# Attention scores from two float32r parts a factor, two heads side by side in the array's rows

## Chip, core and metric
The kernel runs on one core of one Trainium2 chip. The metric is the device time of one execution in microseconds (us), with the median of several runs.

## What is computed
Two transformer layers run over x of shape (2, 1024, 256), with 16 heads of 16 elements. The first has adaptive layer norm, a key and query mask and an MLP; the second has attention and norms only. All is float32. Cut to what matters here:

```python
def layer0(x, c, mask):                       # conditional block with MLP
    shift1, scale1, gate1, shift2, scale2, gate2 = split(silu(c) @ ada_w.T + ada_b, 6)
    q, k, v = heads(modulate(layernorm(x), shift1, scale1) @ qkv_w.T + qkv_b)
    s = q @ k.T * 16 ** -0.5                  # (2, 16, 1024, 1024)
    s = where(mask_q & mask_k, s, -1e9)
    x = x + gate1 * (softmax(s) @ v @ proj_w.T + proj_b)
    h = modulate(layernorm(x), shift2, scale2)
    return x + gate2 * (gelu(h @ fc1_w.T + fc1_b) @ fc2_w.T + fc2_b)

def layer1(x, w):                             # no mask, no MLP
    q, k, v = heads(sln(x, w) @ Wqkv.T + bqkv)
    h1 = (softmax(q @ k.T) / 16) @ v @ Wp.T + bp + x
    return sln(h1, w) + h1
```

## The kernel before
The work is a list of events that `schedule()` writes; each engine walks the list in order and does its own part, so the list sets the order on every queue. There are four units (layer times batch element), each with 8 items: 4 groups of 4 heads (`HG`) times 2 halves of 512 queries. An item has 8 steps, one per block of 128 keys.

*Scores.* A float32 factor is split into three bf16 parts. `split` (L861 to L864 on DVE for two jobs, L1047 to L1050 on POOL for 30) rounds, subtracts, rounds, subtracts; SP stores the parts to `q_parts` and `k_parts` (L427), and `load_group` (L451, L454) brings them back stacked in 96 rows of the slot tiles `qs` and `ks`, such that one matmul sums the six products that count (`BLOCKS = (3, 2, 1)`). Row 96 carries the mask (L459, L461, loaded when the mask changes); rows 97 to 99 of `ks` are ones and of `qs` the three parts of the negated row maximum.

*A step on PE.* Four `st` matmuls (L568: transposed scores, 128 keys by 512 queries, 100 rows) alternate with four `smax` matmuls (L550: scores of 128 queries by 512 keys, 97 rows) that belong to steps 13 ahead (`LEAD`). Then side work (`extra`), then `pv` (L583): four heads in four 32-column strips of the array, float32, into the bank `acc`. DVE reduces each `smax` bank to a maximum (L881). After 32 of them it negates the maxima (`neg`, L888), POOL splits them (L1059 to L1062), PE transposes them (`mrow`, L557), ACT copies them (L683) and SP puts them into three rows of `qs` (L470). ACT takes the exponential of each `st` bank into `prob` (L692). PE may run ahead through seven banks, which all these results take in turn (`wait_bank`).

*Side work.* qkv of the next unit (L531 with `qf` on ACT L676 or DVE L850), v (L539), transposes (L521, L592, L600), projection (L609), fc1 (L621; ACT, POOL and ACT again make the tanh, DVE L938 the gelu) and fc2 (L631). `gi` holds the cube for the tanh, `vq` the validity of the queries. A prologue makes the norm, qkv and parts of unit 0, then 13 steps of maxima alone with unit 1's qkv beside them; the last 13 to 14 steps of unit 3 make no maxima.

The line that sets a step's order is this:

```python
plan += [st[0], *sm[0], st[1], *sm[1], st[2], *sm[2], st[3], *sm[3], *extra]
```

Of the kernel before, what the change touches and what calls it, by code (L numbers as in the profile page):

```python
# [19 lines left out]
HG = 4  # L20
# [36 lines left out]
def schedule():  # L57
# [76 lines left out]
    for u in range(UNITS):  # L134
# [16 lines left out]
        for i in range(ITEMS):  # L151
            for s in range(KT):
# [11 lines left out]
                plan += [st[0], *sm[0], st[1], *sm[1], st[2], *sm[2], st[3], *sm[3], *extra]  # L164
# [43 lines left out]
def build(nc, x, cT, mask, adaT, WgT, WbT, qkvT0, qkvT1, projT0, projT1, fc1T, fc2T, cols, rows, out):  # L208
# [18 lines left out]

    q_parts = nc.dram_tensor("q_parts", (2, 3, QH, C, QW), BF16, kind="Internal").ap()
    k_parts = nc.dram_tensor("k_parts", (2, 3, C, N), BF16, kind="Internal").ap()

    mask_rows = nc.dram_tensor("mask_rows", (3, 2, N), BF16, kind="Internal").ap()

    with ExitStack() as ctx:
# [24 lines left out]
        mpart = sb("mpart", [P, 2, 3, HG * TQ], BF16)  # L258
        mrow = sb("mrow", [3 * HG * TQ, 2, P], BF16)
# [34 lines left out]
        mk = otok[:, :, :].rearrange("p t c -> p (t c)").bitcast(BF16)[0:3, 0:2 * N].rearrange("p (s n) -> p s n", s=2)  # L294
# [100 lines left out]
        def _(sp):  # L395
            def load_x(b, th):
# [20 lines left out]
            def store_parts(u, j):  # L417
# [9 lines left out]
                sp.dma_start(dst.rearrange("r c n -> c r n"), parts[:, (n - 1) % 2, :, :]).then_inc(stored[(n - 1) % 2], 16)  # L427

            def load_group(u, g):
# [8 lines left out]
                if n < SLOTS:  # L438
                    sp.wait_ge(ones_done[n], 1)
# [16 lines left out]
                if new_mask(u, g):
                    m = kind(u)
                    for qh in range(QH):
                        sp.dma_start(qs[s][ROW_MASK:ROW_MASK + 1, qh, :, :],  # L459
                                     mask_rows[m:m + 1, 0:1, qh * QW:(qh + 1) * QW].to_broadcast([1, HG, QW])).then_inc(loaded[s], 16)  # L460
                    sp.dma_start(ks[s][ROW_MASK:ROW_MASK + 1, :, :],  # L461
                                 mask_rows[m:m + 1, 1:2, :].to_broadcast([1, HG, N])).then_inc(loaded[s], 16)
# [183 lines left out]
        def _(act):  # L646
# [494 lines left out]
```

## Time and profile before

| what | us |
|---|---|
| median of 3 runs | 1082.79 |
| lowest and highest run | 1082.76, 1089.21 |
| profiled execution, first to last instruction (its span; its own time is not given apart) | 1085.9 |

The profile is of one execution of the core. PE is TensorE's matmuls, PEld its weight loads, DVE VectorE, ACT ScalarE, POOL GpSimd, SP the queue that issues most DMAs. A float32 matmul shows as two records, a bf16 one as one. Record ends are modelled and overlap, so the starts tell the pace. Times in the rows are us from the span's start.

### The profile page before, as it was taken

Reading aid. Unit: us, or ns where it says so; the run is one execution under the profiler, and the core shown is the slowest. Engines: PE = TensorE matmul, PEld = TensorE weight load, DVE = VectorE, ACT = ScalarE, POOL = GpSimd, SP = SyncE. Lnnn points to the kernel's source line nnn. Section 1 sums busy time; section 2 is a strip of 40 time slices with the busy share of each in tenths; the row PEclk is TensorE's granted clock in tenths of the full one; section 3 lists DMA queues with packets and bytes.
Section 4 is the critical chain, followed back from the end, with each engine's and each line's share of the span. In section 5 each row is a group of like instructions: output and inputs, shape, how many; then the busy total and the mean of one; then the engine's idle time right before and its main releaser. Section 6 shows DMA issues by size and latency. Waiting matters only on the chain.

```text
span 1085.9 us, 16212 instructions
## 1 busy us (share of the span) xinstructions
PE 1029.0 (95%) x5392; PEld 437.9 (40%) x5392; DVE 823.9 (76%) x1543; ACT 659.6 (61%) x1314; POOL 277.1 (26%) x422
## 2 busy tenths in 40 slices
PE   5787999999999999998899999999998999999995
PEld 3542333333444554553234445554432443323332
DVE  5689888888788666676577976667766889998825
ACT  1012677777567667665566585677555666677782
POOL 6784400000004123115700141223264001100002
PEclk9898999999999999998999999999998999999998
DMA  7525640024120300001723003000017030300001
GB/s 262 132 88 117 145 101 2 1 52 69 27 34 2 59 2 1 1 1 44 157 36 60 1 2 59 2 1 1 15 59 160 2 59 21 65 16 2 1 2 39
DMA packets 31700, 51.56 MB, mean 47 GB/s; under 512 B 6929, under 2 KB 25435, under 8 KB 29954
## 3 DMA queue, kind: packets, MB, share of 16 engines
q1 hardware_dynamic: 30910, 48.81, 20.0%
q10 hardware_dynamic: 708, 1.72, 0.4%
q8 instruction: 43, 0.70, 0.3%
q14 instruction: 39, 0.32, 0.1%
HBM read 35.43 MB, written 14.69 MB: 46 GB/s over the span
## 4 chain that ended last, share of the span: by engine, by line
PE 76%; DVE 8%; POOL 5%; issue 5%; DMA 4%; SPq 2%; ACT 0%; POOLq 0%; DVEq 0%
PE acc L583 20%; PE bank L568 19%; PE bank L550 17%; PE bank L621 5%; PE bank L631 5%; DVE mx L881 4%; PE bank L531 2%; PE bank L539 2%; PE bank L609 2%; DVE xn L839 2%; POOL parts L1050 1%; POOL qf L1048 1%; DMA ks<-mask_rows 1%; PE bank L592 1%; SPq L451 1%
## 5 line engine op out<-in xcount | busy, mean ns | idle before, releaser
L881 DVE TENSOR_REDUCE mx<-bank 128x1 f32<-128x512 f32 x1024 | 636.0, 683 | 139.6 <-PE bank L550 138.2
L692 ACT ACTIVATE prob<-bank 128x512 f32<-128x512 f32 x1024 | 530.1, 605 | 193.5 <-PE bank L568 193.2
L550 PE MATMUL bank<-ks,qs 97*128 97x512 bf16 x1024 | 390.9, 387 | 13.0 <-DMA ks<-mask_rows 9.3
L568 PE MATMUL bank<-qs,ks 100*128 100x512 bf16 x1024 | 388.1, 385 | 3.3 <-DMA qs<-mrow 2.3
L583 PE MATMUL acc<-prob,va 128*17 128x512 f32 x2048 | 272.5, 604 | 0.5 <-ACT prob L692 0.5
L568 PEld LDWEIGHTS bank<-qs,ks 100*128 100x128 bf16 x1024 | 99.4, 98 | 319.9 <-issue 106.8
L550 PEld LDWEIGHTS bank<-ks,qs 97*128 97x128 bf16 x1024 | 101.6, 99 | 114.5 <-DMA ks<-mask_rows 10.0
L1059 POOL TENSOR_SCALAR mpart<-negm 128x16 bf16<-128x16 f32 x32 | 7.0, 217 | 393.7 <-DVE negm L888 393.7
L583 PEld LDWEIGHTS acc<-prob,va 128*17 128x17 f32 x2048 | 34.0, 95 | 83.6 <-ACT prob L692 61.3
L531 PE MATMUL bank<-hT,wqkv 128*128 128x512 f32 x128 | 62.7, 631 | 3.9 <-ACT hT L666 2.8
L1082 POOL TENSOR_SCALAR gi<-gi 128x512 f32<-128x512 f32 x32 | 19.9, 621 | 179.1 <-ACT ge L721 179.1
L699 ACT ACTIVATE oraw<-acc 128x512 f32<-128x512 f32 x32 | 19.2, 599 | 73.5 <-PE acc L583 73.5
L621 PE MATMUL bank<-hT,wfc 128*128 128x256 f32 x256 | 60.9, 380 | 0.6 <-DVE mx L881 0.6
L631 PE MATMUL bank<-wfc,ge 128*128 128x256 f32 x256 | 56.9, 380 | 0.0
L676 ACT ACTIVATE qf<-bank,col 128x512 f32<-128x512 f32 x24 | 16.5, 687 | 64.5 <-PE bank L531 42.4
L621 PEld LDWEIGHTS bank<-hT,wfc 128*128 128x128 f32 x256 | 47.8, 189 | 11.5 <-DVE mx L881 3.4
L631 PEld LDWEIGHTS bank<-wfc,ge 128*128 128x128 f32 x256 | 48.1, 190 | 8.2 <-DVE mx L881 1.7
L720 ACT ACTIVATE gi<-bank,col 128x256 f32<-128x256 f32 x64 | 30.4, 475 | 26.6 <-PE bank L621 26.6
L917 DVE TENSOR_TENSOR tmp<-bank,gate 128x256 f32<-128x256 f32 x32 | 13.4, 420 | 37.2 <-PE bank L631 37.2
L1083 POOL TENSOR_TENSOR gi<-gi,ge 128x512 f32<-128x512 f32 x32 | 40.7, 1273 | 2.7
L531 PEld LDWEIGHTS bank<-hT,wqkv 128*128 128x128 f32 x128 | 25.1, 200 | 31.4 <-issue 27.0
L1048 POOL TENSOR_TENSOR qf<-qf,parts 128x512 f32<-128x512 f32 x30 | 35.1, 1168 | 2.5
(93 smaller groups left out, 688.9 us busy)
## 6 DMA issues: line engine op xcount, KB each, us to landing
q_parts<-parts SPq DMA_DIRECT2D x16, 384.0 KB, 2.5
k_parts<-parts SPq DMA_DIRECT2D x16, 384.0 KB, 2.6
qs<-q_parts SPq DMA_DIRECT2D x32, 192.0 KB
ks<-k_parts SPq DMA_DIRECT2D x16, 384.0 KB
qs<-q_parts SPq DMA_DIRECT2D x32, 128.0 KB
ks<-k_parts SPq DMA_DIRECT2D x16, 256.0 KB
xs<-in_x SPq DMA_DIRECT2D x4, 512.0 KB, 10.8
qs<-q_parts SPq DMA_DIRECT2D x32, 64.0 KB
```

What stands on the lines that cost most here:

```text
L531: mm = pe.matmul(bank_[:, :], wqkv[u // B][:, k, side * C + cc * P:side * C + (cc + 1) * P], hT[:, k, th * 512:(th + 1) * 512], start=(k = ...
L539: mm = pe.matmul(bank_[:, 0:C], hT[:, k, t * P:(t + 1) * P], wqkv[u // B][:, k, 2 * C:3 * C], start=(k == 0), stop=(k == CC - 1))
L550: pe.matmul(wait_bank(pe, e)[:, :], qs[s][0:ROW_MAX, i % 2, h, qt * P:(qt + 1) * P], ks[s][0:ROW_MAX, h, kh * 512:(kh + 1) * 512], start=T ...
L568: pe.matmul(wait_bank(pe, e)[:, :], ks[sl][0:ROWS, h, s * P:(s + 1) * P], qs[sl][0:ROWS, i % 2, h, :], start=True, stop=True).then_inc(st_ ...
L583: mm = pe.matmul(acc[h * CW:h * CW + VW, :], va[:, s, (i // 2) * HG + h, :], prob[:, (n - 1) % 2, h, :], start=(s == 0), stop=(s == KT - 1 ...
L621: mm = pe.matmul(bank_[:, f * BW:(f + 1) * BW], wfc1[:, k, c0:c0 + P], hT[:, k, tb * BW:(tb + 1) * BW], start=(k == 0), stop=(k == CC - 1))
L631: mm = pe.matmul(bank_[:, 0:C], ge[:, f, t * P:(t + 1) * P], wfc2[:, f, :], start=(f == 0), stop=(f == FC - 1))
L692: act.activation(prob[:, step % 2, h, :], bank_of(e)[:, :], ACT.Exp).then_inc(exp_done, 1)
L720: act.activation(gi[:, (n - 1) % 2, k, :], bank_[:, k * BW:(k + 1) * BW], ACT.Square, bias=b_)
L881: dve.tensor_reduce(mx[:, item(u, i) % 2, m // 2, m % 2:m % 2 + 1], bank_of(e)[:, :], AX.X, ALU.max).then_inc(mx_out, 1)
L1048: link(pool.tensor_tensor(f, f, parts[:, k, 0, :], ALU.subtract))
L1083: pool.tensor_tensor(g, g, ge[:, 2 * f2:2 * f2 + 2, :], ALU.mult).then_inc(cube_done, 1)
```

## The change
Each factor is split into two float32r parts instead of three bf16 ones; three products count (`BLOCKS = (2, 1)`), which takes 48 rows, with the mask in row 48 and two rows for the maxima after it: 51 rows of 64. Heads 0 and 1 of a group lie in rows 0 to 63 of the slot tiles, heads 2 and 3 in rows 64 to 127. The order within a step and the order of the maxima are such that each score matmul lies in the other half than the one ahead of it. Tile sizes in bytes stay; DRAM copies become float32; `vq` moves into `gi`, the bf16 identity goes, and `mrow` transposes in float32.

```diff
-BLOCKS = (3, 2, 1)
+HALF = 64
+PARTS = 2
+BLOCKS = (2, 1)
 ROW_MASK = sum(BLOCKS) * HD
 ROW_MAX = ROW_MASK + 1
-ROWS = ROW_MAX + 3
+ROWS = ROW_MAX + PARTS
+ROW_ONES = 32
+TILES = P // HALF
+PAIRS = HG // TILES
...
-                plan += [st[0], *sm[0], st[1], *sm[1], st[2], *sm[2], st[3], *sm[3], *extra]
+                plan += [st[0], *sm[0], *sm[1], st[1], st[2], *sm[2], *sm[3], st[3], *extra]
...
-        parts = sb("parts", [P, 2, 3, 512], BF16)
-        qs = [sb(f"qs{i}", [P, QH, HG, QW], BF16) for i in range(SLOTS)]
-        ks = [sb(f"ks{i}", [P, HG, N], BF16) for i in range(SLOTS)]
+        parts = sb("parts", [P, 2, PARTS, 512], F32R)
+        qs = [sb(f"qs{i}", [P, QH, PAIRS, QW], F32R) for i in range(SLOTS)]
+        ks = [sb(f"ks{i}", [P, PAIRS, N], F32R) for i in range(SLOTS)]
...
-                r0 = 0
-                for r, w in enumerate(BLOCKS):
-
-                    for qh in range(QH):
-                        q = q_parts[u % 2, r:r + 1, qh, group, :].rearrange("r (d h) n -> d r (h n)", d=HD)
-                        sp.dma_start(qs[s][r0:r0 + w * HD, qh, :, :].rearrange("p h n -> p (h n)"),
-                                     q.to_broadcast([HD, w, HG * QW])).then_inc(loaded[s], 16)
+                for tile in range(TILES):
+                    r0 = tile * HALF
+                    for part, w in enumerate(BLOCKS):
+
+                        for qh in range(QH):
+                            q = q_parts[u % 2, part:part + 1, qh, group, :].rearrange("r (d t h) n -> t d r (h n)", d=HD, t=TILES)[tile]
+                            sp.dma_start(qd[s][r0:r0 + w * HD, qh, :, :].rearrange("p h n -> p (h n)"),
+                                         q.to_broadcast([HD, w, PAIRS * QW])).then_inc(loaded[s], 16)
...
-                for part in range(3):
-                    sp.dma_start(qs[s][ROW_MAX + part:ROW_MAX + part + 1, qh, :, :].rearrange("o h q -> o (h q)"),
-                                 mrow[part * HG * TQ:(part + 1) * HG * TQ, k, :]).then_inc(mrow_in[k], 16)
+                for n in range(TILES * PARTS):
+                    row_ = n // PARTS * HALF + ROW_MAX + n % PARTS
+                    sp.dma_start(qd[s][row_:row_ + 1, qh, :, :].rearrange("o h q -> o (h q)"),
+                                 mrow[n * PAIRS * TQ:(n + 1) * PAIRS * TQ, k, :]).then_inc(mrow_in[k], 16)
...
-                h, qt, kh = m // 8, m // 2 % 4, m % 2
+                h, qt, kh, tile = m // 16, m // 4 % 4, m // 2 % 2, 1 - m % 2
+                rows_ = slice(tile * HALF, tile * HALF + ROW_MAX)
...
-                pe.matmul(wait_bank(pe, e)[:, :], qs[s][0:ROW_MAX, i % 2, h, qt * P:(qt + 1) * P], ks[s][0:ROW_MAX, h, kh * 512:(kh + 1) * 512],
+                pe.matmul(wait_bank(pe, e)[:, :], qs[s][rows_, i % 2, h, qt * P:(qt + 1) * P], ks[s][rows_, h, kh * 512:(kh + 1) * 512],
...
-                _, u, i, s, h = e
-                n = counts[e]
+                _, u, i, s, n4 = e
+                h, tile = n4 // TILES, n4 % TILES
+                rows_ = slice(tile * HALF, tile * HALF + ROWS)
...
-                pe.matmul(wait_bank(pe, e)[:, :], ks[sl][0:ROWS, h, s * P:(s + 1) * P], qs[sl][0:ROWS, i % 2, h, :],
+                pe.matmul(wait_bank(pe, e)[:, :], ks[sl][rows_, h, s * P:(s + 1) * P], qs[sl][rows_, i % 2, h, :],
...
                 link(pool.tensor_scalar(parts[:, k, 0, :], f, 1.0, 0.0, ALU.mult, ALU.add))
-                link(pool.tensor_tensor(f, f, parts[:, k, 0, :], ALU.subtract))
-                link(pool.tensor_scalar(parts[:, k, 1, :], f, 1.0, 0.0, ALU.mult, ALU.add))
-                pool.tensor_tensor(parts[:, k, 2, :], f, parts[:, k, 1, :], ALU.subtract).then_inc(parts_done[k], 1)
+                pool.tensor_tensor(parts[:, k, 1, :], f, parts[:, k, 0, :], ALU.subtract).then_inc(parts_done[k], 1)
...
```

The first place is on PE, a step with the transpose of the maxima in unit 0; `bank<-qs,ks` is `st`, `bank<-ks,qs` is `smax`, `acc<-prob,va` is PV; the number behind `bank` is the bank's, behind `qs` and `ks` the slot's. Before:

```order
L568 MATMUL bank3<-qs1,ks1 128x512
L550 MATMUL bank4<-ks2,qs2 128x512
L568 MATMUL bank5<-qs1,ks1 128x512
L550 MATMUL bank6<-ks2,qs2 128x512
L568 MATMUL bank0<-qs1,ks1 128x512
L550 MATMUL bank1<-ks2,qs2 128x512
L568 MATMUL bank2<-qs1,ks1 128x512
L550 MATMUL bank3<-ks2,qs2 128x512
L557 MATMUL bank4<-idb,mpart 48x128
L583 MATMUL acc<-prob,va 17x512 x4
```

and now:

```order
L583 MATMUL bank3<-qs1,ks1 128x512
L564 MATMUL bank4<-ks2,qs2 128x512
L564 MATMUL bank5<-ks2,qs2 128x512
L583 MATMUL bank6<-qs1,ks1 128x512
L583 MATMUL bank0<-qs1,ks1 128x512
L564 MATMUL bank1<-ks2,qs2 128x512
L564 MATMUL bank2<-ks2,qs2 128x512
L583 MATMUL bank3<-qs1,ks1 128x512
L571 MATMUL bank4<-idf,mpart 32x128
L598 MATMUL acc<-prob,va 17x512 x4
```

As many score matmuls stand ahead of the transpose and of PV; the two kinds now come in the order one, two, two, two, one, which with the halves given to each makes every neighbour lie in the other half.

The second is SP's queue, the load of the first group into slot 0, with its mask rows. Before:

```order
L451 DMA qs0<-q_parts 48x1x2048 x2
L454 DMA ks0<-k_parts 48x1x4096
L451 DMA qs0<-q_parts 32x1x2048 x2
L454 DMA ks0<-k_parts 32x1x4096
L451 DMA qs0<-q_parts 16x2048 x2
L454 DMA ks0<-k_parts 16x4096
L459 DMA qs0<-mask_rows 1x4x512 x2
L461 DMA ks0<-mask_rows 1x4x1024
```

and now:

```order
L463 DMA qs0<-q_parts 32x1x1024 x2
L466 DMA ks0<-k_parts 32x1x2048
L463 DMA qs0<-q_parts 16x1024 x2
L466 DMA ks0<-k_parts 16x2048
L471 DMA qs0<-mask_rows 1x2x512 x2
L473 DMA ks0<-mask_rows 1x2x1024
L463 DMA qs0<-q_parts 32x1x1024 x2
L466 DMA ks0<-k_parts 32x1x2048
```

The last two rows begin the second half of the partitions, which repeats the six rows above it. The load's 12 DMAs have become 18, each with half as many heads in it, and what stands behind them in the queue comes after six more.

## Rows read from the trace of the kernel before

**Rows 1.** The page, costliest groups (line engine op, shapes, count | busy, mean ns | idle before).
```profile
L881 DVE TENSOR_REDUCE mx<-bank 128x1 f32<-128x512 f32 x1024 | 636.0, 683 | 139.6 <-PE bank L550 138.2
L692 ACT ACTIVATE prob<-bank 128x512 f32<-128x512 f32 x1024 | 530.1, 605 | 193.5 <-PE bank L568 193.2
...
L583 PE MATMUL acc<-prob,va 128*17 128x512 f32 x2048 | 272.5, 604 | 0.5 <-ACT prob L692 0.5
L568 PEld LDWEIGHTS bank<-qs,ks 100*128 100x128 bf16 x1024 | 99.4, 98 | 319.9 <-issue 106.8
...
L631 PEld LDWEIGHTS bank<-wfc,ge 128*128 128x128 f32 x256 | 48.1, 190 | 8.2 <-DVE mx L881 1.7
```

**Rows 2.** Busy time by stage: stretch, length, PE, PEld, DVE, ACT, POOL, clock, DMA, GB/s.
```profile
0.00:98.50 98.50, 71.96 (x245) 40.32 (x245) 73.32 (x151) 13.05 (x19) 72.00 (x82) 0.90 0.49 149
98.50:295.40 196.90, 196.44 (x1096) 66.17 (x1096) 172.25 (x298) 137.46 (x271) 17.80 (x48) 0.99 0.30 59
295.40:584.70 289.30, 280.74 (x1468) 130.56 (x1464) 206.08 (x384) 183.64 (x372) 82.04 (x120) 0.98 0.17 34
873.80:1031.50 157.70, 156.37 (x885) 53.57 (x882) 143.50 (x265) 110.04 (x217) 13.81 (x36) 1.00 0.14 28
1031.50:1063.40 31.90, 31.74 (x194) 10.67 (x197) 10.60 (x29) 26.85 (x55) 5.14 (x10) 1.00 0.01 2
```

**Rows 3.** Timeline of PE in a plain step of unit 0 (start us, us, engine line op).
```profile
257.41 0.39 PE L568 MATMUL bank<-qs,ks 100*128 100x512 bf16 x1
257.63 0.38 PE L550 MATMUL bank<-ks,qs 97*128 97x512 bf16 x1
...
258.95 0.38 PE L550 MATMUL bank<-ks,qs 97*128 97x512 bf16 x1
259.26 1.05 PE L583 MATMUL acc<-prob,va 128*17 128x512 f32 x8
260.24 0.39 PE L568 MATMUL bank<-qs,ks 100*128 100x512 bf16 x1
```

**Rows 4.** Timeline of DVE, maxima alone in the prologue and in plain steps.
```profile
87.74 14.65 DVE L881 TENSOR_REDUCE mx<-bank 128x1 f32<-128x512 f32 x24
...
263.72 2.48 DVE L881 TENSOR_REDUCE mx<-bank 128x1 f32<-128x512 f32 x4 [0.35 <-PE bank L550]
```

**Rows 5.** Busy time by item: one of unit 0, then items of unit 1.
```profile
244.50:267.80 23.30, 23.30 (x138) 7.30 (x141) 20.67 (x37) 17.17 (x36) 0.85 (x4) 1.00 0.50 78
298.20:332.30 34.10, 33.52 (x194) 15.95 (x197) 30.24 (x65) 19.68 (x39) 5.21 (x10) 1.00 0.17 29
332.30:484.40 152.10, 150.86 (x805) 78.82 (x804) 104.60 (x196) 104.78 (x222) 39.32 (x56) 1.00 0.07 12
484.40:528.50 44.10, 40.78 (x174) 15.16 (x173) 27.31 (x49) 23.75 (x43) 24.01 (x32) 0.92 0.17 55
528.50:587.50 59.00, 55.58 (x300) 20.63 (x299) 43.94 (x77) 35.43 (x69) 13.51 (x23) 0.97 0.42 79
```

**Rows 6.** Chain of waits, the MLP of one item (start us, us, what).
```profile
364.04 6.97 PE bank L631 x32
...
373.84 1.73 PE bank L621 x8
```

**Rows 7.** Timeline of PE, transposes of the normed rows.
```profile
620.52 1.09 PE L521 MATMUL bank<-idf,xn 128*128 128x128 f32 x8
```

**Rows 8.** Chain of waits, splits and load ahead of unit 2.
```profile
519.32 1.18 POOL qf L1048
...
526.76 0.57 SPq L451
...
533.44 5.97 DMA ks<-mask_rows
```

**Rows 9.** Timeline of PE where that load is waited for.
```profile
539.46 0.39 PE L550 MATMUL bank<-ks,qs 97*128 97x512 bf16 x1 [3.42 <-DMA ks<-mask_rows]
```

**Rows 10.** Busy time and granted clock (third number from the end) after a wait.
```profile
98.80:103.10 4.30, 4.22 (x12) 1.61 (x13) 4.02 (x7) 3.00 (x6) 0.00 (x0) 0.61 1.03 184
```

More of the change, by code:

```diff
@@ L10 @@
 F32 = mybir.dt.float32
+F32R = mybir.dt.float32r
 BF16 = mybir.dt.bfloat16
@@ L362, in loads @@
             before = loads(*divmod(n - SLOTS, GROUPS)) if n >= SLOTS else 0
-            return before + (QH + 1) * (len(BLOCKS) + (1 if new_mask(u, g) else 0))
+            return before + TILES * (QH + 1) * (len(BLOCKS) + (1 if new_mask(u, g) else 0))
         def item(u, i):
@@ L395, in _ @@
         def _(sp):
+            qd = [q[:, :, :, :].bitcast(F32) for q in qs]
+            kd = [k[:, :, :].bitcast(F32) for k in ks]
             def load_x(b, th):
@@ L456, in load_group @@
[L456 to L462, printed above, removed]
+                for tile in range(TILES):
[5 more added lines that the diff above has]
+                                         q.to_broadcast([HD, w, PAIRS * QW])).then_inc(loaded[s], 16)
+                        k = k_parts[u % 2, 0:w, group, :].rearrange("r (d t h) n -> t d r (h n)", d=HD, t=TILES)[tile]
+                        sp.dma_start(kd[s][r0:r0 + w * HD, :, :].rearrange("p h n -> p (h n)"), k).then_inc(loaded[s], 16)
+                        r0 += w * HD
+                    if new_mask(u, g):
+                        m = kind(u)
+                        for qh in range(QH):
+                            sp.dma_start(qd[s][r0:r0 + 1, qh, :, :],
+                                         mask_rows[m:m + 1, 0:1, qh * QW:(qh + 1) * QW].to_broadcast([1, PAIRS, QW])).then_inc(loaded[s], 16)
+                        sp.dma_start(kd[s][r0:r0 + 1, :, :],
+                                     mask_rows[m:m + 1, 1:2, :].to_broadcast([1, PAIRS, N])).then_inc(loaded[s], 16)
@@ L681, in mrow_ @@
                 if k >= 2:
-                    act.wait_ge(mrow_in[k % 2], 48 * (k // 2))
-                act.activation(mrow[:, k % 2, :], bank_[0:3 * HG * TQ, 0:P], ACT.Identity).then_inc(job_act, 1)
+                    act.wait_ge(mrow_in[k % 2], 16 * TILES * PARTS * (k // 2))
+                act.activation(mrow[:, k % 2, :], bank_[0:PARTS * HG * TQ, 0:P], ACT.Identity).then_inc(job_act, 1)
             def st(e):
-                _, u, i, s, h = e
+                _, u, i, s, n4 = e
+                h = n4 % TILES * PAIRS + n4 // TILES
                 n = counts[e]
@@ L880, in smax @@
                 dve.wait_ge(mx_full, n)
-                dve.tensor_reduce(mx[:, item(u, i) % 2, m // 2, m % 2:m % 2 + 1], bank_of(e)[:, :], AX.X, ALU.max).then_inc(mx_out, 1)
+                h, qt, kh = (1 - m % 2) * PAIRS + m // 16, m // 4 % 4, m // 2 % 2
+                dve.tensor_reduce(mx[:, item(u, i) % 2, h * TQ + qt, kh:kh + 1], bank_of(e)[:, :], AX.X, ALU.max).then_inc(mx_out, 1)
             def neg(e):
@@ L1000, in _, with fill @@
             pool.wait_ge(mask_filled, 2)
-            pool.memset(ks[0][ROW_MASK:ROWS, :, :], 1.0).then_inc(ones_done[0], 1)
-            pool.wait_ge(ones_done[0], 1)
+            def fill(s):
+                for tile in range(TILES):
+                    pool.memset(ks[s][tile * HALF + ROW_ONES:(tile + 1) * HALF, :, :].bitcast(F32), 1.0).then_inc(ones_done[s], 1)
+                    pool.wait_ge(ones_done[s], tile + 1)
+            fill(0)
             def ones(s):
```

47 lines of the change are left out of this document (18 added, 29 removed).

## The prediction
> **What bounds the kernel now.** I read the page's costliest groups first [rows 1]: 1024 maxima on VectorE (DVE), 1024 exponentials on ScalarE (ACT), and DVE waits 138.2 us for PE under the maxima. Then I cut the span at the attention blocks. Rows 2 are, in order: the prologue, the attention of unit 0, of unit 1 (unit 2 reads alike), unit 3 while maxima are still made, and unit 3 without them; the 22.5 us from 1063.40 to the end are the tail. PE is busy 196.44 of 196.90, 280.74 of 289.30 and 156.37 of 157.70 us in the attention stages. Since busy matmul time is partly modelled, the next view has to confirm it. DVE follows with 172.25, 206.08 and 143.50 us; ACT stays lower [rows 2].
>
> That view is a plain step of unit 0 in the timeline [rows 3]. Score matmuls start every 0.22 us (257.41, 257.63, up to the eighth at 258.95), the PV group at 259.26 and the next score matmul at 260.24: 2.83 us a step. Eight scores take 1.75 us; 0.1 us passes between the end of the last one's stream and PV; PV with what is behind it takes 0.98 us. DVE needs 2.48 us for the step's four maxima, then waits 0.35 us for PE [rows 4]. Where nothing holds it, it made 24 in 14.65 us, 0.61 each [rows 4]. So PE ends last by 0.35 us and DVE is the next engine. An item of eight plain steps takes 23.30 us, with 20.67 us of DVE and 17.17 of ACT [rows 5].
>
> **The change on PE.** Both kinds of score now contract 51 or 49 rows, in rows 0 to 63 or 64 to 127 of the array, and the sequence alternates between the halves. If neighbours run side by side, a pair costs what one costs now. That needs two things that no row shows for scores. First, overlap. The PV group bears it out for the array's columns: eight float32 records of 604 ns each [rows 1] are through in 0.98 us [rows 3]. Outside PV, eight such records of half as many columns take 1.73 us [rows 6], so eight of 512 columns in a row would take 3.5 us. Second, float32r at bf16's rate: between 0.22 us for 512 columns (bf16 now) and 0.87 us (float32: two records of 0.43). A pair thus costs between 0.22 us and, without overlap at float32's rate, 1.7 us. Weights of four bytes load slower, 190 ns against 98 [rows 1]; but eight transposing records, each with its own 128 columns of such weights, are through in 1.09 us [rows 7], under 0.14 us each with the last one's end in it, so two loads about fit under one pair. I take 0.22 us a pair, by the rows nearest in kind (bf16 scores and packed PV): 0.87 us of scores a step for 1.75.
>
> Two pages of the Trainium skill bear on this. *FP8 and Floating Point Precision* says that the reduced mode reads four-byte floats, truncates them to 22 bits and needs no four passes as true float32 does; by that a float32r score costs 0.22 us. *TensorE: Matmul & The Clock Gate* (Part 3, packing small matmuls) says that four row tiles gained 3.07 times and not four; an estimate from that page is 0.28 us a pair, and a sum near 1004 us. No row here shows either.
>
> Small additions on PE: the 0.1 us between scores and PV stay [rows 3], and where fc1, fc2, transposes or v stand between (about 110 steps) there may be a second such gap, 11 us in all, since these use the whole array. The 32 transposes of the maxima become float32, 0.1 us more each.
>
> *TensorEngine Tiling (Array Packing)*, "Key Properties", says that a change of tiling mode drains the engine, which speaks against this change in just those steps. By that rule the second gap is there, by the rows alone it may be nothing: 11 us of PE time between the two, of which DVE hides half.
>
> **What is late next.** In a plain step PE then has 0.87 + 0.98 + 0.2 = 2.1 us, ACT 4 x 0.52 = 2.1 [rows 1], DVE 2.48. DVE sets the time if it gets its banks. With seven of them PE issues a step's third maximum once the previous step's fourth is reduced, so DVE holds about 3.4 reductions (2.1 us) when PE turns to PV. PV takes 1.2 us with its gaps, and the next maxima are ready 0.4 us after: 0.5 us to spare, which the oT transposes of one step in eight use up.
>
> Stage by stage, as before and as I take it:
> - Prologue, 98.50: see the loads below; 94.5.
> - Unit 0, 196.90: DVE's 172.25, plus 0.3 us lost per item: 174.6.
> - Unit 1, first item, 34.10: PE's 33.52 less 7.0 falls under DVE's 30.24 [rows 5]; 31.
> - Unit 1, the four items with the MLP, 152.10 [rows 5], 38.0 each. The fc2 pair takes 6.97 us of PE and stays, as each fc1 does, 1.73 [rows 6]; but the steps between are bound by ACT: 104.78 / 4 = 26.2 us an item, 22 of it ahead of the last tanh (two steps of exponentials come after). Then follow one step's maxima and the last gelu on DVE, 3 us, the fc2 pair, 6.97, and PV, 1.1: 33 us. The middle items take 37.2 now, so 4.2 less in each of four: 135.3.
> - Fifth item, 44.10, of which PE is busy 40.78 [rows 5]: DVE's xn, for which PE waits, is left alone by the change; 3 less, 41.
> - Items six and seven, 59.00, with DVE 43.94 [rows 5] and 3.42 us of waiting for a load [rows 9]: 44 + 4 + 2 = 50. Unit 1 in all 257.3, unit 2 likewise.
> - Unit 3, 157.70, with DVE 143.50: 148.5. Its last 31.90 us make no maxima and keep ACT and PE equally busy: 31.5. Tail 22.5, unchanged.
>
> **The loads.** Splitting a factor goes from four operations to two: a float32 subtraction of 1.17 us [rows 8] and a rounding of about half that leave POOL's chain, 1.9 us a split with the gaps. A store carries 512 KB for 384. A group's load carries the same 1536 KB, in 12 DMAs for 9 (18 for 12 with a mask). SP issues one in 0.6 us, so the last leaves 3 to 4 us later. But today's last one is issued at 533.44, 6.7 us after the first at 526.76, and lands 5.97 us later [rows 8], behind the data of the others. I take the load as bound by its data: nothing to 3 us more, against 3.9 saved by two splits ahead of it. PE's time up to the load shrinks by 4 us as well, so the wait grows from 3.42 to about 4, as used above. If the issue is not hidden it costs up to 3 us at each of two unit starts. In the prologue splits and load give about 3 us and POOL's lead over the maxima 1; its 52 maxima are at DVE's pace already [rows 4]. The max rows leave in 4 DMAs for 3, four steps (10 us) ahead of their use, and the fills of ones, the identity that is gone and vq's new place are beside other work; the fills cost up to 3.5 us once if they are not.
>
> Sum: 94.5 + 174.6 + 257.3 + 257.3 + 148.5 + 31.5 + 22.5 = 986.2 against the profiled span of 1085.9, 99.7 less. That span stands 3.1 us above the median of the runs, 1082.79, so the forecast is 1082.8 - 99.7 = **983 us**.
>
> **Rivals.**
> - *Pairs overlap poorly, 0.32 us (chance 0.13).* Each half waits for its own slow weights, 190 ns for 98 [rows 1]. A plain step on PE is then 4 x 0.32 + 1.2 = 2.5 us, level with DVE, and the ring of banks costs tenths: unit 0 181, units 1 and 2 269 each, unit 3 185, with the ends as above 1021, by the median 1018 us. Rows 7 speak against it.
> - *The change doesn't do what it says (0.12).* The halves don't overlap at 0.22, or do at 0.43 each. Scores cost 1.75 us a step as now, PE bounds everything, gaps and transposes add 14 us, splits give 4 back: 1093 us. For it: no row shows row tiles or float32r. Against it: how well columns overlap in PV.
> - *Slower (0.05).* Float32r streams 512 columns in 0.43 us, as a float32 record does, and the halves don't overlap. Each of 243 steps with both kinds of score has 3.4 us of them for 1.75: 406 us more, near 1490. It is slower than now from 0.44 us a pair upward.
> - *The clock (0.02).* After a wait the granted clock averaged 0.61 of full [rows 10], so part of that stretch ran at 1.2 GHz. If a PE that is busy three quarters of the time fell to 1.2 GHz in a quarter of the stretches, a step there would take 3.7 us for 2.6: about 40 more, 1023 us. Today it is 1.00 wherever PE is full [rows 5].
>
> **How the numbers follow.** Forecast 0.68. With the poor overlap and the clock it makes 0.83, and reaches from 955 (the MLP items bound by PE's sum, 31 each, and the fifth item following PE: 28 less) to 1045 (poor overlap and each load's 3 us, the second gaps unhidden); 1093 and 1490 stay outside, 0.17. Under 1% (11 us) a change can't be told from none here. Faster by over 1%: 0.68 + 0.13, less 0.01, = 0.80. The case at 1093 lies on the edge of 1%: 0.08 same, 0.04 slower. With the slow case and 0.03 for what I don't see, slower is 0.12.
>
> **What would show it.** Score matmuls starting in twos under 0.05 us apart, with 0.22 us from two to two; DVE near full in unit 0 and PV groups 2.5 us apart; DVE's wait for PE well under 138.2 us; an MLP item at 33 us; unit 3's end unchanged. It is wrong if the starts of a pair are 0.2 apart or more, if a plain step stays at 2.8 us, or if a reduction takes longer than 0.62 us while two banks are written.

## The result, and where the time went

The changed kernel takes 1047.99 us (median of 4 runs, 1046.60 to 1049.78) against 1082.87 for the kernel before, a ratio of 0.966 (95% interval 0.964 to 0.969): 35 us faster, where 100 were forecast, and 3 us outside the range of 955 to 1045. Its profiled span is 1044.6 us. The page's costliest groups, after the change (columns as in [rows 1]):

```profile
L896 DVE TENSOR_REDUCE mx<-bank 128x1 f32<-128x512 f32 x1024 | 634.0, 681 | 109.6 <-PE bank L564 103.2
...
L583 PEld LDWEIGHTS bank<-qs,ks 51*128 51x128 f32 x1024 | 168.8, 187 | 323.6 <-DVE mx L896 122.0
```

The maxima cost what they did. VectorE (DVE) still waits 103.2 us for the scores (138.2 before [rows 1]): it did not become the bound. The weights of a score load in 187 ns, 98 before. Busy time by stage, cut at the same places of the program as [rows 2] (prologue, units 0, 1 and 3 with maxima, unit 3 without):

```profile
0.00:93.70 93.70, 75.11 (x249) 42.20 (x249) 65.31 (x146) 13.59 (x20) 48.45 (x54) 0.90 0.56 186
93.70:283.50 189.80, 188.66 (x1102) 79.12 (x1102) 172.05 (x299) 136.80 (x271) 14.46 (x32) 0.96 0.25 59
283.50:561.60 278.10, 269.93 (x1476) 138.80 (x1472) 202.53 (x384) 183.12 (x372) 65.61 (x88) 1.00 0.16 39
839.50:991.70 152.20, 149.54 (x888) 62.63 (x884) 143.18 (x265) 110.22 (x217) 11.27 (x24) 0.99 0.14 29
991.70:1023.10 31.40, 28.98 (x195) 10.56 (x198) 10.32 (x28) 26.39 (x55) 4.72 (x8) 1.00 0.01 2
```

Both ends came out as forecast (prologue 93.7 for 94.5, last stage 31.4 for 31.5, tail 21.5 for 22.5). The miss lies in the stages with both kinds of score: unit 0 15.2 us over its forecast, units 1 and 2 20.8 and 20.6, unit 3 3.7. A plain step of unit 0, in the timeline of all engines with shapes kept apart (start us, us, engine line op, count, idle before):

```profile
254.40 0.50 PE L583 MATMUL bank<-qs,ks 51*128 51x512 f32 x1
...
254.41 0.73 PE L564 MATMUL bank<-ks,qs 49*128 49x512 f32 x2
...
254.75 0.63 PE L583 MATMUL bank<-qs,ks 51*128 51x512 f32 x2
...
254.94 2.06 ACT L708 ACTIVATE prob<-bank 128x512 f32<-128x512 f32 x4 [0.53 <-PE bank L583]
254.99 0.63 PE L564 MATMUL bank<-ks,qs 49*128 49x512 f32 x2
255.59 0.18 PEld L583 LDWEIGHTS bank<-qs,ks 51*128 51x128 f32 x1 [0.42 <-ACT prob L708]
255.59 0.50 PE L583 MATMUL bank<-qs,ks 51*128 51x512 f32 x1
256.01 0.13 PEld L598 LDWEIGHTS acc<-prob,va 128*17 128x17 f32 x8 [0.25 <-ACT prob L708]
...
257.00 0.18 PEld L583 LDWEIGHTS bank<-qs,ks 51*128 51x128 f32 x1 [0.85 <-DVE mx L896]
```

The reader is to see three things. First, float32r is one record a score, and pairs do run side by side: st0 and sm0 both start at 254.40, the next pair 0.34 us later and the third 0.24 after that. Second, the last score, st3, does not: its partner sm3 is under way while st3 starts alone at 255.59, and its weights were held for ScalarE's exponential (ACT prob). That is the exponential of st0 of the same step, begun at 254.94 (the four merged in that row follow one another); st3 is the eighth fill of a step on a ring of seven banks, so it needs the bank that st0 took 1.19 us before. Third, 0.43 us pass from st3 to the product PV and 0.98 from PV to the next step: 2.60 us a step for 2.83 [rows 3], with DVE at 2.48. The waits of the score weights for ACT over the span, before and after:

```profile
PEld bank L568 <- ACT prob L692: 31.5, 37, 0.9
```

```profile
PEld bank L583 <- ACT prob L708: 95.0, 228, 0.9
```

(us, times, longest us). 37 such waits became 228, over the 256 steps.

Where other work stands in the step almost nothing was gained. A step with one fc1 of unit 1, before and after, in PE's timeline:

```profile
376.92 0.39 PE L568 MATMUL bank<-qs,ks 100*128 100x512 bf16 x1
...
378.46 0.38 PE L550 MATMUL bank<-ks,qs 97*128 97x512 bf16 x1
378.67 1.89 PE L621 MATMUL bank<-hT,wfc 128*128 128x256 f32 x8
380.50 1.05 PE L583 MATMUL acc<-prob,va 128*17 128x512 f32 x8
```

```profile
364.94 0.49 PE L583 MATMUL bank<-qs,ks 51*128 51x512 f32 x1
...
366.12 0.49 PE L583 MATMUL bank<-qs,ks 51*128 51x512 f32 x1
366.54 1.99 PE L636 MATMUL bank<-hT,wfc 128*128 128x256 f32 x8
368.47 1.05 PE L598 MATMUL acc<-prob,va 128*17 128x512 f32 x8
```

From the first score to fc1 it was 1.75 us and is 1.60: 1.18 until st3 has its bank, and 0.42 from st3 to fc1, where 0.21 passed before. From fc1 to PV it is 1.93 for 1.83. So 0.05 us is left of a gain that should have been 0.9.

In units 1 and 2 the gain sits elsewhere, in the items whose q and k parts are split for the next unit. Busy time by item (a plain item of unit 0; then of unit 1 the four items with the MLP, the fifth, and items six and seven, counted from 0 as in the prediction and in [rows 5]):

```profile
126.10:147.70 21.60, 21.53 (x135) 8.74 (x134) 20.57 (x36) 17.07 (x35) 5.94 (x11) 1.00 0.60 190
...
320.40:472.30 151.90, 148.33 (x812) 84.04 (x808) 104.50 (x196) 104.56 (x222) 37.65 (x48) 1.00 0.06 12
472.30:510.50 38.20, 37.06 (x178) 15.35 (x174) 24.37 (x49) 23.44 (x44) 13.93 (x18) 1.00 0.33 104
510.50:564.40 53.90, 51.45 (x300) 22.44 (x292) 43.20 (x77) 35.17 (x69) 9.23 (x15) 1.00 0.33 77
```

The plain item fell from 23.30 to 21.60, the MLP items only from 152.10 to 151.90, the fifth from 44.10 to 38.20 and the last two from 59.00 to 53.90 [rows 5]. Three things show for the latter two. First, GpSimd (POOL) takes two operations a split. Of the last pair of splits that the first load of unit 2 needs, these are the first operation and the last:

```profile
500.70 0.62 POOL L1063 TENSOR_SCALAR parts<-qf 128x512 fp32r<-128x512 f32 x1 [5.11 <-ACT qf L691]
...
503.35 1.28 POOL L1064 TENSOR_TENSOR parts<-qf,parts 128x512 fp32r<-128x512 f32 x1
```

The pair takes 3.9 us, where it ran from 518.61 to 526.21, 7.6 us, before. The load's first DMA follows it in both kernels (505.18 now, 526.76 before [rows 8]), and the load is now waited for 0.41 us, not 3.42 [rows 9]:

```profile
518.12 0.50 PE L564 MATMUL bank<-ks,qs 49*128 49x512 f32 x2 [0.41 <-DMA ks<-mask_rows]
```

Second, the four normalisations of the fifth item (xn, on DVE), for which the transposes wait, are no longer stretched by a POOL that is splitting: first before, then after.

```profile
495.51 4.03 DVE L839 TENSOR_SCALAR xn<-xs,mv,rstd 128x256 f32<-128x256 f32 x4
```

```profile
483.06 1.38 DVE L855 TENSOR_SCALAR xn<-xs,mv,rstd 128x256 f32<-128x256 f32 x4
```

Third, the clock. Before the change PE waited 3.32 us for that xn, and what came behind ran slower:

```profile
500.19 1.97 PE L521 MATMUL bank<-idf,xn 128*128 128x128 f32 x8 [3.32 <-DVE mx L881]
502.09 1.91 PE L583 MATMUL acc<-prob,va 128*17 128x512 f32 x8
```

This PV group took 1.91 us for the 1.05 of [rows 3], which is TensorE at 1.2 GHz instead of 2.4. The granted clock of the fifth item was 0.92 of full and that of the last two 0.97 [rows 5]; after the change, where PE waits 1.06 us for xn, both are 1.00.

### The profile page after: what moved, and what is told of

It reads as the page before. It is cut to its first block, busy times and chain, and to the rows that moved or that the text cites. A ratio compares the mean times of both kernels' runs of the same rounds, so it can differ in the third digit from the quotient of the medians.

```text
span 1044.6 us, 16257 instructions
## 1 busy us (share of the span) xinstructions
PE 992.5 (95%) x5424; PEld 477.6 (46%) x5424; DVE 807.6 (77%) x1539; ACT 658.5 (63%) x1314; POOL 214.4 (21%) x300
## 4 chain that ended last, share of the span: by engine, by line
PE 66%; DVE 14%; issue 7%; ACT 4%; SPq 4%; POOL 3%; DMA 2%; POOLq 0%; ACTq 0%; DVEq 0%
PE acc L598 17%; PE bank L583 17%; DVE mx L896 10%; PE bank L564 8%; PE bank L636 6%; PE bank L646 5%; PE bank L544 4%; PE bank L552 2%; ACT prob L708 2%; PE bank L624 2%; PE bank L607 1%; SPq L463 1%; PE bank L534 1%; POOL gi L1095 1%; PE bank L526 1%
## 5 line engine op out<-in xcount | busy, mean ns | idle before, releaser
L896 DVE TENSOR_REDUCE mx<-bank 128x1 f32<-128x512 f32 x1024 | 634.0, 681 | 109.6 <-PE bank L564 103.2
L583 PE MATMUL bank<-qs,ks 51*128 51x512 f32 x1024 | 370.1, 450 | 5.8 <-DMA qs<-mrow 1.6
L564 PE MATMUL bank<-ks,qs 49*128 49x512 f32 x1024 | 316.6, 442 | 9.8 <-DMA ks<-mask_rows 5.4
L583 PEld LDWEIGHTS bank<-qs,ks 51*128 51x128 f32 x1024 | 168.8, 187 | 323.6 <-DVE mx L896 122.0
L598 PE MATMUL acc<-prob,va 128*17 128x512 f32 x2048 | 278.6, 604 | 2.4 <-ACT prob L708 2.4
L564 PEld LDWEIGHTS bank<-ks,qs 49*128 49x128 f32 x1024 | 154.4, 189 | 49.4 <-DVE mx L896 15.5
L1073 POOL TENSOR_SCALAR mpart<-negm 128x16 fp32r<-128x16 f32 x32 | 7.0, 220 | 385.9 <-DVE negm L903 385.9
L598 PEld LDWEIGHTS acc<-prob,va 128*17 128x17 f32 x2048 | 39.6, 95 | 65.0 <-ACT prob L708 38.0
L636 PE MATMUL bank<-hT,wfc 128*128 128x256 f32 x256 | 63.8, 392 | 0.7 <-DVE mx L896 0.6
L736 ACT ACTIVATE gi<-bank,col 128x256 f32<-128x256 f32 x64 | 30.3, 474 | 25.4 <-PE bank L636 25.4
L932 DVE TENSOR_TENSOR tmp<-bank,gate 128x256 f32<-128x256 f32 x32 | 13.4, 419 | 37.3 <-PE bank L646 37.3
L1064 POOL TENSOR_TENSOR parts<-qf,parts 128x512 fp32r<-128x512 f32 x30 | 38.5, 1284 | 2.5
```

The lines of the kernel that those rows point to most:

```text
L564: pe.matmul(wait_bank(pe, e)[:, :], qs[s][rows_, i % 2, h, qt * P:(qt + 1) * P], ks[s][rows_, h, kh * 512:(kh + 1) * 512], start=True, sto ...
L583: pe.matmul(wait_bank(pe, e)[:, :], ks[sl][rows_, h, s * P:(s + 1) * P], qs[sl][rows_, i % 2, h, :], start=True, stop=True).then_inc(st_fu ...
L598: mm = pe.matmul(acc[h * CW:h * CW + VW, :], va[:, s, (i // 2) * HG + h, :], prob[:, (n - 1) % 2, h, :], start=(s == 0), stop=(s == KT - 1 ...
L636: mm = pe.matmul(bank_[:, f * BW:(f + 1) * BW], wfc1[:, k, c0:c0 + P], hT[:, k, tb * BW:(tb + 1) * BW], start=(k == 0), stop=(k == CC - 1))
L736: act.activation(gi[:, (n - 1) % 2, k, :], bank_[:, k * BW:(k + 1) * BW], ACT.Square, bias=b_)
L896: dve.tensor_reduce(mx[:, item(u, i) % 2, h * TQ + qt, kh:kh + 1], bank_of(e)[:, :], AX.X, ALU.max).then_inc(mx_out, 1)
```

## The experiments

Theory A: the ring of seven banks sets the pace of the scores, since the eighth waits for its own step's first exponential, and st3 loses its partner. Rivals: B, TensorE's own pace (slow float32r weights, changes between kinds of matmul); C, DVE's pace; D, the pairs don't really overlap. Theory E, beside A: more than half of the gain is not the scores' but the shorter splits'. e1, e2, e3 and e7 ran once each, the others four times or more; e1 and e2 leave out part of what a right result needs and serve for their times alone. "Step" is the time from one PV's start to the next, in steps that make maxima; the kinds are medians over all steps with the same other work, worked out from the records of the PV group in each trace:

```
kind of step (count)         before  after   e1    e2    e3    e4    e9    e6    e10
plain (91)                    2.83   2.60   2.51  3.02  2.73  2.60  2.60  2.60  2.83
maxima transposed (14)        3.00   2.61   2.77  3.03  2.91  2.81  2.80  2.61  3.00
the one behind these (16)     2.83   2.79   2.70  3.25  2.93  2.60  2.59  2.79  2.83
oT transposes (16)            3.27   3.27   3.06  3.47  3.48  3.08  3.09  3.27  3.27
v projection (15)             3.70   3.66   3.23  3.92  3.96  3.65  3.39  3.66  3.70
fc1 (8)                       4.56   4.51   4.09  4.76  4.82  4.24  4.24  4.52  4.56
fc1, maxima transposed (8)    4.73   4.67   4.86  4.76  5.10  4.68  4.69  4.67  4.73
two fc2 (8)                   9.80  10.03  10.10  9.93 10.27  9.42  9.42 10.01  9.80
```

**e1, seven fills a step** (on the changed kernel).

```
-fills = [e for e in plan if taker(e) is not None or e[0] in ("st", "smax")]
+fills = [e for e in plan if taker(e) is not None or e[0] == "st" or e[0] == "smax" and e[3] % 4 < 3]
...
+            if e[0] == "smax" and e[3] % 4 == 3:      # in bank_of: sm1's bank again
+                e = (*e[:3], e[3] - 2)
...
+                if m % 4 == 3:                        # in smax, on PE
+                    return
...
-act.activation(prob[:, step % 2, h, :], bank_of(e)[:, :], ACT.Exp)
+act.activation(prob[:, step % 2, h, :], bank_of(e)[:, :], ACT.Exp, scale=0.0)
...
```

> Edit on the changed kernel: the fourth score for the maxima of each step (sm3) is not computed; VectorE's fourth reduction of the step reads the bank of the second one again, so VectorE and ScalarE do as many instructions as before, and a step fills 7 banks instead of 8. The maxima are then of other scores, and the exponentials take scale 0, so that every weight is 1; nothing else is left out. Theory A (ring of seven banks: st3 is the eighth fill, takes the bank of its own step's st0 and waits for that one's exponential, 1.19 us after st0's start, where its pair could have started 0.37 us sooner): st3's wait goes, the plain step falls from 2.60 to about 2.49 (VectorE's four reductions), steps with other work lose 0.2 to 0.37 each; about 1000 us in all. Rival B (TensorE's own pace, slow float32r weights and changes between kinds of matmul): st3 stands alone already, so leaving its partner out gives nothing, 1043 to 1048. Rival C (VectorE's pace sets the step everywhere): no change, 1048.

Measured 1013.8 us, 34 less. The v and fc1 steps lose 0.43 and 0.42, as theory A has it; rivals B and C, which allowed 5 us, fall. The plain step's median is 2.51, but these steps scatter from 2.15 to 2.88, and a plain item of unit 0 as a whole takes 21.3 us for 21.6 to 21.7: where DVE is nearly full, the ring's wait costs little. Unit 0's first item takes 23.30 us for 26.70, and there the granted clock is 0.96 for 0.83, so these 3.4 us can't be put down to the ring (in e4 and e9 that item is 2.2 and 1.8 us shorter in the same way). The total was put 14 us too low: the fc2 steps, and those in which the maxima are transposed, gained nothing. The four MLP items of unit 1 fell from 151.90 to:

```profile
313.20:456.50 143.30, 136.37 (x781) 78.03 (x784) 104.84 (x196) 105.18 (x222) 37.63 (x48) 1.00 0.07 13
```

A plain step of unit 1 in PE's timeline:

```profile
359.22 0.50 PE L587 MATMUL bank<-qs,ks 51*128 51x512 f32 x1
...
359.81 0.40 PE L568 MATMUL bank<-ks,qs 49*128 49x512 f32 x1
360.04 0.42 PE L587 MATMUL bank<-qs,ks 51*128 51x512 f32 x1
360.40 1.05 PE L602 MATMUL acc<-prob,va 128*17 128x512 f32 x8
```

st3 starts 0.23 us after its forerunner and 0.82 after the first score, where it took 1.19 before the edit.

**e2, no pairs.**

```
-rows_ = slice(tile * HALF, tile * HALF + ROWS)      # st; smax alike
+rows_ = slice(0, P)
...
-act.activation(prob[:, step % 2, h, :], bank_of(e)[:, :], ACT.Exp)
+act.activation(prob[:, step % 2, h, :], bank_of(e)[:, :], ACT.Exp, scale=0.0)
...
```

> Edit on the changed kernel: every score matmul contracts over all 128 rows instead of one half of them (the unused rows of qs are set to 0 at the start), so no two can lie side by side; 8 banks a step as before. Scores are then of two heads together, and the exponentials take scale 0. Theory A (the halves overlap, and the ring costs 0.37 us a step): the eight start one after the other at 0.22 to 0.24, 1.65 us from first to last, over the 1.19 at which the bank is free, so st3's wait disappears and the plain step is 1.65 + 0.43 + 0.98 = 3.06 us, 0.46 above now; about 1048 + 240 x 0.4 = 1145 us, and above the kernel before. Rival D (the paired starts 4 ns apart are only how the records are modelled, the array works through them one after the other): no change, 1048.

Measured 1108.7 us, 61 more than the changed kernel and 24 more than the kernel before. The plain step is 3.02 (3.06 expected), so the halves do overlap and rival D falls. One step with an fc1 in PE's timeline:

```profile
389.33 0.50 PE L583 MATMUL bank<-qs,ks 128*128 128x512 f32 x1
389.67 0.63 PE L564 MATMUL bank<-ks,qs 128*128 128x512 f32 x2
390.13 0.62 PE L583 MATMUL bank<-qs,ks 128*128 128x512 f32 x2
390.60 0.63 PE L564 MATMUL bank<-ks,qs 128*128 128x512 f32 x2
391.06 0.39 PE L583 MATMUL bank<-qs,ks 128*128 128x512 f32 x1
391.29 1.89 PE L636 MATMUL bank<-hT,wfc 128*128 128x256 f32 x8
393.11 1.05 PE L598 MATMUL acc<-prob,va 128*17 128x512 f32 x8
```

One float32r score after another takes 0.23 us (389.67, 390.13, 390.60 are two apart), against 0.22 in bf16 [rows 3], and the first 0.34. The run shows one thing more: with all 128 rows in use, fc1 starts 0.23 us after the last score and PV 1.82 after fc1, as fast as in the kernel before, where with the halves it was 0.42 and 1.93. So the second gap belongs to the halves and not to float32r. The total was forecast 36 us too high, because in steps with fc1 or v the pairs are worth 0.25 us and not 0.4; the ring's wait of 0.37 us, which e2 does not have, accounts for the rest.

**e3 and e7, a ring of six** (on the changed kernel, on the kernel before).

```
-BANKS = 7
+BANKS = 6
```

> Edit on the changed kernel: BANKS = 6, nothing else. Theory A (the ring sets the run of scores): now sm3 takes st0's bank and waits 1.19 us, and st3 takes sm0's, which VectorE frees only in its turn; plain step 2.60 -> 2.7 to 2.9, 1070 to 1110 us. Rival B (TensorE's own pace): no wait for a bank ends a run of scores, within 1% of 1048.

> Edit on the kernel before: BANKS = 6. Theory A: in its order and at its pace the seventh fill of a step starts 1.32 us after the first, later than the 1.19 at which the first one's bank is free, so six banks nearly do: +0 to 1.2%, 1083 to 1096, where the same edit cost the changed kernel 5.1%. Rival (the kernel leans on the seventh bank whatever its scores): 5% here too, 1135 or more.

Measured 1101.86 us for e3, 5.1% over the changed kernel, and 1092.4 for e7, 0.9% over the kernel before. The same edit, and the new order leans on the ring where the old one hardly did. In e3 the wait moved to the score that takes st0's bank now, sm3: its kind (L564) is held for the exponential 233 times, 134.2 us in all.

**e4, the other work in the middle of the step** (on the changed kernel); **e8**, the same on the kernel before.

```
-plan += [st[0], *sm[0], *sm[1], st[1], st[2], *sm[2], *sm[3], st[3], *extra]
+late = [e for e in extra if e[0] == "v"]
+extra = [e for e in extra if e[0] != "v"]
+plan += [st[0], *sm[0], *sm[1], st[1], *extra, st[2], *sm[2], *sm[3], st[3], *late]
```

> Edit on the changed kernel: a step's other work (all but the v projections, which wait for the product just behind them) stands between its second and third pair of scores instead of behind st3. Theory A (ring): the other work fills the time until st0's bank is free, st3 starts paired, and each of the some 110 steps with other work loses 0.3 to 0.45 us; 998 to 1015 us. Rival B (TensorE's own pace): nothing is hidden, and one more change between kinds of matmul costs 0.1 to 0.2 us in each of those steps, 1055 to 1070 us.

> Edit on the kernel before: the move of e4, other work (but the v projections) between sm1 and st2. Theory A (in the kernel before no score waits for a bank of its own step): nothing to hide, within 1% of 1083. Rival (work in the middle helps in any order of scores, as by giving VectorE and ScalarE their work sooner): -15 us or more as in e4, 1068 or less.

Measured 1030.21 us for e4 (ratio to the kernel before 0.949, 0.946 to 0.953), 18 less than the changed kernel, and 1077.41 for e8 (0.997, 0.995 to 0.999), 5 less, with its fc1 step at 4.56 as before. So rival B falls, and the cause of e4's gain is missing in the old order. But e4 gave less than was expected, 15 us over the upper end; PE's timeline of the fc1 step says why:

```profile
361.66 0.50 PE L585 MATMUL bank<-qs,ks 51*128 51x512 f32 x1
...
362.00 0.40 PE L585 MATMUL bank<-qs,ks 51*128 51x512 f32 x1
362.32 1.99 PE L638 MATMUL bank<-hT,wfc 128*128 128x256 f32 x8
364.25 0.50 PE L585 MATMUL bank<-qs,ks 51*128 51x512 f32 x1
...
364.59 0.40 PE L585 MATMUL bank<-qs,ks 51*128 51x512 f32 x1
364.92 1.05 PE L600 MATMUL acc<-prob,va 128*17 128x512 f32 x8
```

In this step nothing waits for a bank any more, but each block of two pairs costs 0.66 us (0.34 for the first pair, 0.32 up to the other kind of matmul), 1.3 for the two, against 1.60 with the wait. Without the wait and in one block the step is 4.09 us (e1), here 4.24: of the 0.42 us that the wait was worth the second change of kind takes back a third.

**e5, half the product in the middle of plain steps** (on e4).

```
...
+half = [("pva", ...)]   # heads 0 and 2 of the previous step's product; heads 1 and 3 stay at the end
+mid, end_ = (extra, half) if extra else (half, [])
+plan += [st[0], *sm[0], *sm[1], st[1], *mid, st[2], *sm[2], *sm[3], st[3], *late, *end_]
```

> Edit on e4: a step with no other work now has half of the previous step's product (heads 0 and 2) between its second and third pair of scores, and the other half behind st3; steps with other work are as in e4. Theory A (ring): four fills, half a product, four fills leave no fill waiting for a bank of its own step, so the plain step is set by VectorE's four reductions: 2.60 to 2.49 us, 99 steps, 11 us; about 1019. Rival B (each change between scores and products costs TensorE 0.1 to 0.2 us, and that binds): no gain or 10 to 20 us lost, 1030 to 1050.

Measured 1087.68 us, 57 more than e4; neither theory had that. In a plain step no score waited for a bank; the product itself doubled. Its four heads of 17 columns each stream at the same time beside one another in the array's columns (eight records in 0.98 us [rows 3]), so two heads take as long as four: in this trace half a product stood between blocks of scores for the full 0.97 us, twice in a step. Here such a group is not worth cutting.

**e9, v projections one step later** (on e4).

```
-if i == ITEMS - 1 and s > 0 and not last:
-    extra.append(("v", u + 1, s - 1))
-if i == 0 and s == 0 and u > 0:
-    extra.append(("v", u, KT - 1))
+if i == ITEMS - 1 and s > 1 and not last:
+    extra.append(("v", u + 1, s - 2))
+if i == 0 and s < 2 and u > 0:
+    extra.append(("v", u, KT - 2 + s))
...
-plan += [st[0], *sm[0], *sm[1], st[1], *extra, st[2], *sm[2], *sm[3], st[3], *late]
+plan += [st[0], *sm[0], *sm[1], st[1], *extra, st[2], *sm[2], *sm[3], st[3]]
```

> Edit on e4: the v projection of key tile t for the next unit comes one step later, behind the product that frees its rows, and so can stand in the middle of the step with the other work. Theory A (ring): the 24 steps with a v projection lose what they still keep in e4, 3.65 to about 3.25 us (what e1 showed for them), 9 us in all: 1018 to 1024. Rival B (they are bound by TensorE's own pace): within 3 us of e4's 1030.

Measured 1019.82 us (ratio to the kernel before 0.941, 0.938 to 0.944): the v step fell to 3.39. This is the fastest version, 63 us under the kernel before and 28 under the changed one, from two changes of order alone.

**e6, long splits on the changed kernel; e10, short splits on the kernel before.**

```
 link(pool.tensor_scalar(parts[:, k, 0, :], f, 1.0, 0.0, ALU.mult, ALU.add))
+link(pool.tensor_tensor(parts[:, k, 1, :], f, parts[:, k, 0, :], ALU.subtract))
+link(pool.tensor_scalar(parts[:, k, 0, :], f, 1.0, 0.0, ALU.mult, ALU.add))
 pool.tensor_tensor(parts[:, k, 1, :], f, parts[:, k, 0, :], ALU.subtract).then_inc(parts_done[k], 1)
```

```
+link(dve.memset(parts[:, :, 2, :], 0.0))
...
 link(pool.tensor_scalar(parts[:, k, 0, :], f, 1.0, 0.0, ALU.mult, ALU.add))
-link(pool.tensor_tensor(f, f, parts[:, k, 0, :], ALU.subtract))
-link(pool.tensor_scalar(parts[:, k, 1, :], f, 1.0, 0.0, ALU.mult, ALU.add))
-pool.tensor_tensor(parts[:, k, 2, :], f, parts[:, k, 1, :], ALU.subtract).then_inc(parts_done[k], 1)
+pool.tensor_tensor(parts[:, k, 1, :], f, parts[:, k, 0, :], ALU.subtract).then_inc(parts_done[k], 1)
```

> Edit on the changed kernel: each split into parts takes four operations again (the rounding and the subtraction are each done twice), as in the kernel before; nothing else. Theory E (a share of the gain comes from the shorter splits on GpSimd: in the kernel before, the four normalisations of VectorE in item 5 of units 1 and 2 took 4.03 us while GpSimd was splitting, and the steps around them were 3 to 4 us longer than now): items 5 and 6 of units 1 and 2 get back some of that, +6 to +16 us, 1054 to 1064. Rival (that gain came from elsewhere, such as the loads' volume or the scores): within 2 us of 1048.

> Edit on the kernel before: a split makes two parts with two operations; the third part is 0 (set once at the start), so the scores lose their smallest part; loads, stores and score matmuls stay as they are. Theory E (more than half of the change's gain is the splits': e6 gave back 24 of 35 us): 16 to 26 us off, 1057 to 1067. Rival F (the long splits cost only what they cost beside the new scores, where less covers them): 8 us off or less, 1075 or above.

Measured 1071.78 us for e6 (ratio 0.990, 0.986 to 0.993), which gives 24 of the 35 us back, more than the 16 expected, and 1060.42 for e10 (0.978, 0.975 to 0.980), 24 less than the kernel before, measured beside it (1084.59). The two agree: the new scores alone are worth 11 us, the short splits alone 24. In e6's trace the last pair of splits that the first load of unit 2 needs ends with the first row here and PE waits for the load behind it (second row); the xn operations beside a splitting POOL take over twice their time:

```profile
516.22 1.27 POOL L1068 TENSOR_TENSOR parts<-qf,parts 128x512 fp32r<-128x512 f32 x1
...
532.52 0.80 PE L564 MATMUL bank<-ks,qs 49*128 49x512 f32 x2 [6.12 <-DMA ks<-mask_rows]
```

```profile
488.47 3.14 DVE L855 TENSOR_SCALAR xn<-xs,mv,rstd 128x256 f32<-128x256 f32 x4
```

How the 24 us part between the load, xn and the clock that falls behind such waits was not tried apart. The granted clock of items five and six of unit 1 is 0.96 and 0.89 in e6, and 0.92 and 0.94 before the change, where it is 1.00 in both after it and in e10. By the steps where they stand, units 1 and 2 of e6 together are 19.9 us longer than after the change; 6.4 of them lie in the two steps at the xn of each unit (item five), 13.4 in item six, where the load is waited for.

## Why the prediction was wrong, step by step

- *Pairs at 0.22 us, 0.87 a step*: the overlap is there (pairs start under 0.01 us apart, rival "doesn't do what it says" falls by e2), and float32r keeps nearly bf16's pace, but the term was too small: the first pair of a block takes 0.34, the others 0.235. The fourth pair can start 0.81 us after the first where 0.66 was put, 0.15 us a step.
- *"DVE sets the time if it gets its banks"*: **this is the step that failed.** The sentence counted only the banks that DVE frees, and found 0.5 us to spare. The ring also passes through ScalarE: with eight fills on seven banks st3 waits for st0's matmul and exponential, 1.19 us from start to start. While the eight took 1.54 us to start, that was free; at the speed forecast it became the bound. It holds st3 back by 0.37 us in nearly every step, shown by e1 (taken away), e3 (moved and made worse) and e7 and e8 (nearly absent in the old order). Beside other work PE pays that in full (a v or fc1 step is 0.43 and 0.42 us shorter in e1); in the plain items of unit 0 DVE covers most of it. Of the 65 us missed, e1 gives back 34, the 3.4 of the clock among them; the other 31 are in the other points.
- *The stages as a whole*: unit 0 was put at DVE's 172.25 us plus a little. Its plain items nearly did that (21.60, DVE 20.57 of them), but the last item with its v projections is bound by PE and stayed at 30.3 us for 30.5 (27.9 in e1, 27.1 in e9). The same holds for the first and last items of units 1 and 2 and the start of unit 3. A stage's DVE sum beside a stage's PE sum hides that the two bind in different steps; the bound has to be taken step by step.
- *The four MLP items, 135.3 us*: 151.9 measured, no gain. They were called bound by ACT between the fc2 pairs. ACT was not the bound: PE was, busy 148.33 of 151.90 us to ACT's 104.56, with the ring's wait and the second gap. These are 16.6 of unit 1's 20.8 us over the forecast. In e1, with ACT's work as it was, the four take 143.3, so the ring is 8.6 of the 16.6; the other 8.0 are not: an fc1 step is 4.09 us even there.
- *Small additions on PE*: the second gap where other work stands is real and larger than put: fc1 starts 0.42 us after the last score for 0.21, and PV 1.93 after fc1 for 1.83. The page *TensorEngine Tiling (Array Packing)* of the Trainium skill, "Key Properties", says that a change of tiling mode drains the engine. The rows agree: from the last score to fc1 it is 0.32 us in e4's step where pair follows pair in 0.235, and 0.23 in e2, whose scores use all rows.
- *The fifth item, 41, and six and seven, 50*: 38.2 and 53.9, together 92.1 for 91. Splits and load were read rightly in kind, and the wait for the load went from 3.42 to 0.41 us instead of growing. What was not seen is that xn itself would come free: "left alone by the change" was wrong, as xn is slowed by the splits beside it. So the near hit on the sum is in part luck: item five came 2.8 us under its figure and the last two 3.9 over.
- *Prologue, last stage, tail*: 146.6 us for 148.5; the prologue gained 4.8 us where 4.0 were put. Its end, however, left PE at the lower clock: after a stretch in which it was busy 2.93 of 4.00 us (84 to 88 us, clock 0.98) the granted clock is 0.50 (1.2 GHz) from 88 until some 108 us, with PE busy nearly throughout, and the first item of unit 0 took 26.7 us for 24.0.

```profile
96.50:105.40 8.90, 8.90 (x30) 4.27 (x28) 6.74 (x12) 4.92 (x9) 0.42 (x2) 0.50 0.40 84
```

- *The rivals*: "pairs overlap poorly" had named the ring of banks as costing tenths, at 1018 us. Its direction was the real one, its mechanism (each half waiting for its weights) was not. The range ended at 1045, 3 us below the result; none of its cases held the MLP items at their old time.

## What to carry to other kernels

A ring of buffers has a time of its own: with n fills between two fixed points and m buffers, the fill m+1 can't start before the first has been written and read (here 1.19 us), whichever engine reads it. When a change makes the writer faster, work out that time for every reader before calling another engine the next bound; then put work that needs no buffer of the ring's, or other work at all, into the middle of the run, as e4 and e9 did for 28 us. And price a speed-up step by step, not over a stage. Look, too, at what else the edit makes shorter: here the side effect of the change (two operations fewer on GpSimd) brought 24 us and its purpose 11.

## What the hardware showed that was not expected

- Float32r scores of 512 columns follow one another in 0.23 us, one record each; weights load in 187 ns where bf16 took 98. Two in opposite row halves start 0.00 to 0.01 us apart, the first pair of a block takes 0.34 us and each further one 0.235.
- Four operations of DVE from SBUF to SBUF (128x256, float32) took 1.38 us with GpSimd not splitting, 3.14 and 4.03 us while it was, and its reductions from PSUM did not slow (2.47 to 2.48 us for four either way). The overview of the Trainium skill (*Trainium Architecture — The Big Picture*, "What this means for kernel authors") says that VectorE and GpSimd share a port under an exclusive lock; the trace agrees. Before the change the four took 0.84, 1.32, 0.78 and 1.32 us, beside GpSimd operations of 0.62, 1.16, 0.62 and 1.15 us that began within 0.1 us of them, and each ended 0.14 to 0.15 us behind its neighbour; in the changed kernel one takes 0.41.
- Behind a wait of PE of 3.32 us for xn (2.83 in e6) the clock fell to 1.2 GHz and a PV group took 1.91 us for 1.05, with PE at work again; behind the 1.06 us after the change it did not.
- Half of a column-packed product takes as long as the whole: two heads of 17 columns 0.97 us, four 0.98.
- From a score's start to the start of the exponential that reads it 0.54 us pass, and the bank is free 0.65 us later.
